# A Mamba block with an FP4 feed-forward part: stacking the half k tile of the down projection, moving the second norm's sums, and a new order of instructions

### What does this kernel compute?

```python
def layernorm(x):                      # over the last axis, eps 1e-5
    return (x - mean(x)) / sqrt(var(x) + 1e-5)

def mamba(x):                          # x (4, 1024, 256), d_inner 512, 16 states, 4 taps
    xi, z = split(x @ W_in.T)          # W_in (1024, 256)
    u = silu(causal_depthwise_conv(xi, conv_w) + conv_b)
    Bm, Cm = split(u @ W_x.T)
    delta = softplus(u @ W_dt.T + b_dt)
    # h_t = exp(delta * A) * h_(t-1) + u_t * (delta * B)_t ;  y_t = h_t . C_t
    y = scan(...) + u * D
    return (y * silu(z)) @ W_out.T

def fp4(x):                            # blocks of 16 along the last axis
    scale = max(max(abs(block)) / 6, 1e-12)
    return nearest of {0, .5, 1, 1.5, 2, 3, 4, 6} to abs(block / scale), * sign * scale

def ffn(x):                            # w_gate, w_up (704, 256), w_down (256, 704)
    xq = fp4(x)
    h = silu(xq @ fp4(w_gate).T) * (xq @ fp4(w_up).T)
    return fp4(h) @ fp4(w_down).T

x = x + mamba(layernorm(x))
x = x + ffn(layernorm(x))
```

### What was edited?

- Down projection: the half k tile holds its 64 rows twice. GpSimd's rescale writes the last 64 values of a chunk twice, all 128 columns are transposed, and VectorE replaces the second copy by its low part; the weights have two copies as well. One matmul with 128 rows then does high by high and low by high of this tile, so a chunk has 17 matmuls where it had 18, and the low tile has 5 k tiles.
- Second norm: VectorE's statistics and aggregate per chunk are left out. The residual addition accumulates the row sum; ScalarE makes the negative mean and the sum of squares about it; GpSimd makes the factors in three operations. The scale is left larger by sqrt(256) and taken back in the FP4 scales.
- Loads: only the identity, 128 columns, is loaded ahead of the input weights; the other constants come behind the first weight pieces, and five that the core does not read are not loaded. Waits on the constants are moved to where they are read.
- Order: each weight piece has its own slot on each engine, where two pieces per slot went through one pattern; the split of the input weights comes ahead of the norm of the first tile on ScalarE; the lists of all engines have a new order.

The diff, cut to its core (of the lists of steps only samples are shown):

```diff
+NORM = float(DM) ** 0.5
...
+NLOAD = CONSTS["q_one"][1]
...
-FIRST_SLOT, LAST_SLOT = -16, 52
+FIRST_SLOT, LAST_SLOT = -25, 48
...
-        hq_lo = sb("hq_lo", [P, FK, P], F32R)
+        hq_lo = sb("hq_lo", [P, FK - 1, P], F32R)
...
+        def scaled(q, n):
+
+            return NORM if q == "x" and n >= WX else 1.0
...
-            sp.dma_start(cst[:], consts).then_inc(consts_in.sem, 16)
+            sp.dma_start(ident, consts[:, 0:P]).then_inc(ident_in.sem, 16)
             sp.dma_start(win_raw, w_in_t).then_inc(win_in.sem, 16)
             sp.dma_start(qsrc["x"][:], w_gu_v[0]).then_inc(wx_in.sem, 16)
             sp.dma_start(qsrc["h"][:], w_down_v[0]).then_inc(wh_in.sem, 16)
+            sp.dma_start(cst[:, P:NLOAD], consts[:, P:NLOAD]).then_inc(consts_in.sem, 16)
             sp.dma_start(wbc_t[:], w_bc_t).then_inc(wproj_in.sem, 16)
             sp.dma_start(wout_t[:], w_out_t).then_inc(wproj_in.sem, 16)
...
             def load_tile(t):
-                sp.wait_ge(*xt_ps[0].done(t.n - 1))
-                sp.wait_ge(*xt_ps[1].done(t.n - 1))
+                sp.wait_ge(*xt_ps.done(t.n - 1))
...
-                if (i := gu_piece(s, 1, 1)) and i.n:
-                    load_gu(i)
-                if (t := tile(s, -3)) and t.n:
+                if s == 8:
+                    load_gu(Piece(4))
+                if (k := chunk(s, 16)):
+                    store(k)
+                if (k := chunk(s, 9)):
+                    load_chunk(k)
+                if s == 4:
+                    load_gu(Piece(2))
+                if s == 11:
+                    load_gu(Piece(8))
+                if s == 13:
+                    load_gu(Piece(9))
+                if s == 7:
+                    load_gu(Piece(3))
+                if (t := tile(s, 3)) and t.n:
...
-                last.then_inc(xt_ps[k].sem, 1)
+                last.then_inc(xt_ps.sem, 1)
 
             def project(t, m, b, first, done):
 
                 if first:
-                    for k in range(KD):
-                        pe.wait_ge(*xn_lo_set[k].done(t.n))
+                    pe.wait_ge(*xn_lo_set.done(t.n))
...
+                        pe.wait_ge(*consts_in.done(0))
...
-                pe.transpose(last, flat(qsum["h"][:])[:, 5 * P:FF], ident).then_inc(done.sem, 1)
+                pe.transpose(last, flat(qsum["h"][:])[:, 5 * P:], ident).then_inc(done.sem, 1)
 
             def chunk_hq(k):
                 pe.wait_ge(*q_done["h"].done(WH + k.n))
-                transpose_hq(tr_b[1], tr_b[0][:, 3 * P:4 * P], tr_b[0][0:FLAST, 2 * P:3 * P], hq_ps)
+                transpose_hq(tr_b[1], tr_b[0][:, 3 * P:4 * P], tr_b[0][:, 2 * P:3 * P], hq_ps)
 
             def down(k):
                 pe.wait_ge(*hq_set.done(k.n))
                 if k.n == 0:
                     pe.wait_ge(*wd_set.done(WH - 1))
-                passes = [(hq_hi, wd_hi), (hq_hi, wd_lo), (hq_lo, wd_hi)]
-                for n, (v, w) in enumerate(passes):
-                    for i in range(FK):
-                        last = pe.matmul(ffn_b[1][:, 0:DM], v[:, i, :], w[:, i, :], start=n == 0 and i == 0,
-                                         stop=n == len(passes) - 1 and i == FK - 1)
+                pe.matmul(ffn_b[1][:, 0:DM], hq_hi[0:FLAST, 0, :], wd_lo[0:FLAST, 0, :], start=True, stop=False)
+                for i in range(1, FK):
+                    pe.matmul(ffn_b[1][:, 0:DM], hq_hi[:, i, :], wd_hi[:, i, :], start=False, stop=False)
+                for i in range(1, FK):
+                    pe.matmul(ffn_b[1][:, 0:DM], hq_hi[:, i, :], wd_lo[:, i, :], start=False, stop=False)
+                pe.matmul(ffn_b[1][:, 0:DM], hq_hi[:, 0, :], wd_hi[:, 0, :], start=False, stop=False)
+                for i in range(1, FK):
+                    last = pe.matmul(ffn_b[1][:, 0:DM], hq_lo[:, i - 1, :], wd_hi[:, i, :], start=False, stop=i == FK - 1)
                 last.then_inc(down_ps.sem, 1)
 
...
 
             def step(s):
-                if (t := tile(s, -11)):
-                    project_bc(t, 1, 0)
-                if (t := tile(s, -10)):
-                    free_t(t.n, db_set)
-                    project(t, ME + 2, 0, False, z_ps[2])
-                if (k := chunk(s, -6)):
-                    free(s, (out_ready, -3), (h_mul[1], -5))
+                if (t := tile(s, -16)):
+                    free_t(t.n, gz_set[0])
+                    project_bc(t, 0, 0)
+                if (t := tile(s, -18)):
+                    free_t(t.n, xn_lo_set)
+                    project(t, 1, 1, False, x_ps[1])
+                if s == -12:
+                    transpose_gu(Piece(11), 1)
+                if (k := chunk(s, -11)):
+                    free(s, (out_ready, -8), (h_mul[1], -10))
                     if k.n == 1:
                         pe.wait_ge(*wd_set.done(1))
...
-            pe.wait_ge(*consts_in.done(0))
...
+            pe.wait_ge(*ident_in.done(0))
...
+            def chunk_mean(k):
+                act.wait_ge(*x1_set.done(k.n))
+                act.activation(x1_mean[:, k.n:k.n + 1], x1_sum[:, k.n:k.n + 1], ACT.Copy, scale=-1.0 / DM).then_inc(mean_set.sem, 1)
+
+            def chunk_squares(k):
+
+                act.wait_ge(*mean_set.done(k.n))
+                if k.n:
+                    act.wait_ge(*stats[1].done(k.n - 1))
+                act.activation(squares[:], xr[k.j][:, k.c, :], ACT.Square, bias=x1_mean[:, k.n:k.n + 1],
+                               accum_out=x1_square[:, k.n:k.n + 1]).then_inc(stats[1].sem, 1)
+
             def chunk_norm(k):
...
             def x_high(t, k):
-                act.wait_ge(*xt_ps[k].done(t.n))
-                act.activation(xn_hi[:, k, :], proj_b[k][:], ACT.Copy).then_inc(xn_hi_set[k].sem, 1)
+                act.wait_ge(*xt_ps.done(t.n, k + 1))
+                act.activation(xn_hi[:, k, :], proj_b[k][:], ACT.Copy).then_inc(xn_hi_set.sem, 1)
...
-                               scale=-1.0 / TIE).then_inc(q_neg[q].sem, 1)
+                               scale=-scaled(q, n) / TIE).then_inc(q_neg[q].sem, 1)
...
             def step(s):
-                if (t := tile(s, -10)):
+                if s == -12:
+                    negate("x", 10)
+                if s == -12:
+                    magnitude("x", 10)
+                if (t := tile(s, -13)):
+                    weigh_u(t, 1)
+                if s == -15:
+                    negate("x", 5)
...
+                if s == -25:
+                    split_win()
...
-            def ln_stats(n, item, src):
-                for c in range(LN_CHUNKS[n]):
-                    last = dve.bn_stats(lns[n][:, c, :], src[:, c, :])
-                last.then_inc(stats[n].sem, 1)
-                dve.wait_ge(*stats[n].done(item, 1))
-                if item:
-                    dve.wait_ge(*lnfac[n].done(item - 1))
-                for c in range(LN_CHUNKS[n]):
-                    last = dve.bn_aggr(lnm[n][:, c, :], lns[n][:, c, :])
-                last.then_inc(stats[n].sem, 1)
-
             def tile_stats(t):
                 dve.wait_ge(*xf_in.done(t.n))
-                ln_stats(0, t.n, xf)
+                for c in range(NC):
+                    last = dve.bn_stats(lns[:, c, :], xf[:, c, :])
+                last.then_inc(stats[0].sem, 1)
+                dve.wait_ge(*stats[0].done(t.n, 1))
+                if t.n:
+                    dve.wait_ge(*lnfac[0].done(t.n - 1))
+                for c in range(NC):
+                    last = dve.bn_aggr(lnm[:, c, :], lns[:, c, :])
+                last.then_inc(stats[0].sem, 1)
 
             def split_win():
                 dve.wait_ge(*win_split.done(0, 1))
...
             def residual(k):
                 dve.wait_ge(*o_ps.done(k.n))
                 dve.wait_ge(*xr_in[k.j][k.c].done(k.t // 2))
-                dve.tensor_tensor(xr[k.j][:, k.c, :], xr[k.j][:, k.c, :], tr_b[1][:, 0:DM], ALU.add).then_inc(x1_set.sem, 1)
-
-            def chunk_stats(k):
-                dve.wait_ge(*x1_set.done(k.n))
-                ln_stats(1, k.n, xr[k.j][:, k.c:k.c + 1, :])
+                dve.scalar_tensor_tensor(xr[k.j][:, k.c, :], tr_b[1][:, 0:DM], 1.0, xr[k.j][:, k.c, :], ALU.mult, ALU.add,
+                                         accum_out=x1_sum[:, k.n:k.n + 1]).then_inc(x1_set.sem, 1)
...
-                dve.tensor_scalar(lim, qmax[q][:].rearrange("p (a b) -> p a b", b=b), TIE / 6.0, TIE * 1e-12,
+                dve.tensor_scalar(lim, qmax[q][:].rearrange("p (a b) -> p a b", b=b), TIE / 6.0, TIE * 1e-12 / scaled(q, n),
...
             def hq_low(k):
                 dve.wait_ge(*hq_hi_set.done(k.n))
-                dve.tensor_tensor(hq_lo[:], by_k(tr[:, HQ_AT:]), hq_hi[:], ALU.subtract).then_inc(hq_set.sem, 1)
+                dve.tensor_tensor(hq_lo[:], by_k(tr[:, HQ_AT + P:]), hq_hi[:, 1:, :], ALU.subtract)
+                dve.tensor_tensor(hq_hi[FLAST:, 0, :], tr[FLAST:, HQ_AT:HQ_AT + P], hq_hi[FLAST:, 0, :], ALU.subtract).then_inc(hq_set.sem, 1)
...
+                if (k := chunk(s, -12)):
```

(179 more changed lines are left out.)

786 lines of the change are left out of this document (436 added, 350 removed).

### What does the profiler show before the change?

The page is one execution under the profiler, slowest core; times in us unless marked ns, Lnnn a source line. Parts: engine busy times, 40 slices in busy tenths (PEclk is TensorE's granted clock), DMA queues, the critical chain, the costliest instruction groups (busy, mean ns, idle before and its releaser), DMA issues.

```text
span 577.5 us, 10630 instructions
## 1 busy us (share of the span) xinstructions
PE 526.7 (91%) x3318; PEld 468.2 (81%) x3318; DVE 504.7 (87%) x1185; ACT 349.6 (61%) x788; POOL 275.1 (48%) x373
## 2 busy tenths in 40 slices
PE   1667778999999999999999999999999999999885
PEld 1455568879988898989988898889888998899774
DVE  5889897999799988998799979999899879888873
ACT  4367657755696448755785558745865577345331
POOL 1255535634465346634564345633763426644641
PEclk9976999999999999999999999999999999999997
DMA  7120210100000100010000100010000000000000
GB/s 277 54 80 20 73 38 1 46 2 8 12 20 19 56 19 19 19 54 13 20 10 19 56 20 19 19 56 20 19 10 18 21 10 20 20 27 11 20 11 27
DMA packets 16232, 18.55 MB, mean 32 GB/s; under 512 B 1584, under 2 KB 15536, under 8 KB 15920
## 3 DMA queue, kind: packets, MB, share of 16 engines
q1 hardware_dynamic: 16176, 17.87, 9.6%
HBM read 13.67 MB, written 4.19 MB: 31 GB/s over the span
## 4 chain that ended last, share of the span: by engine, by line
PE 75%; DVE 11%; issue 7%; ACT 6%; POOL 1%; ACTq 0%; DVEq 0%; POOLq 0%
PE ffn L481 18%; PE proj L392 13%; PE ffn L503 12%; PE tr L464 8%; PE proj L406 5%; PE y L448 4%; PE tr L456 2%; PE tr L488 2%; PE tr L423 2%; DVE u L1004 2%; PE tr L432 1%; PE tr L434 1%; PE tr L470 1%; ACT hq_hi L818 1%; PE y L450 1%
## 5 line engine op out<-in xcount | busy, mean ns | idle before, releaser
L1437 POOL TENSOR_TENSOR xq_sum<-xq_sum,xq_neg 128x256 f32<-128x256 f32 x44 | 36.6, 831 | 149.4 <-DVE xq_sum L1162 84.8
L812 ACT ACTIVATE sg<-ffn 128x256 f32<-128x256 f32 (+1 forms) x96 | 34.4, 359 | 89.4 <-PE ffn L481 89.2
L1431 POOL TENSOR_TENSOR hq_nrm<-hq_src,hq_inv 128x704 f32<-128x704 f32 x34 | 50.4, 1483 | 48.2 <-DVE hq_inv L1140 48.2
L1004 DVE SCALAR_TENSOR_TENSOR u<-proj,prm,u 128x511 f32<-128x511 f32 (+2 forms) x96 | 70.5, 734 | 2.1 <-ACT u L670 1.6
L1437 POOL TENSOR_TENSOR hq_sum<-hq_sum,hq_neg 128x704 f32<-128x704 f32 x34 | 48.0, 1411 | 35.6 <-DVE hq_sum L1162 35.6
L481 PE MATMUL ffn<-wgu_hi,xq_hi 128*128 128x512 f32 (+1 forms) x192 | 62.0, 404 | 0.8 <-DVE wd_lo L1190 0.8
L464 PE MATMUL tr<-wout_t,yg 128*128 128x256 f32 x256 | 61.0, 381 | 0.0
L392 PE MATMUL proj<-xn_hi,win_hi 128*128 128x512 f32 x128 | 45.4, 437 | 13.9 <-DVE u L1004 4.9
L481 PE MATMUL ffn<-wgu_hi,xq_lo 128*128 128x512 f32 (+1 forms) x192 | 56.5, 375 | 0.0
L481 PE MATMUL ffn<-wgu_lo,xq_hi 128*128 128x512 f32 (+1 forms) x192 | 56.4, 375 | 0.0
L464 PEld LDWEIGHTS tr<-wout_t,yg 128*128 128x128 f32 x256 | 46.2, 190 | 5.0
(11 more groups left out here) (167 smaller groups left out, 1540.8 us busy)
## 6 DMA issues: line engine op xcount, KB each, us to landing
xf<-in_x SPq DMA_DIRECT2D x8, 512.0 KB, 3.7
xr<-in_x SPq DMA_DIRECT2D x32, 128.0 KB, 2.1
out<-xr SPq DMA_DIRECT2D x32, 128.0 KB, 1.7
xq_src<-in_w_gu SPq DMA_DIRECT2D x12, 128.0 KB, 2.0
cst<-in_consts SPq DMA_DIRECT2D x1, 1176.0 KB, 6.4
u<-in_w_in_t SPq DMA_DIRECT2D x1, 1024.0 KB, 8.4
hq_src<-in_w_down SPq DMA_DIRECT2D x2, 352.0 KB, 5.8
wout_t<-in_w_out_t SPq DMA_DIRECT2D x1, 512.0 KB, 9.4
```

The lines of the kernel that those rows point to most:

```text
L812: act.activation(sg[:, 256 * g:256 * g + GW[g]], ffn_b[g % 2][:, 0:GW[g]], ACT.Silu).then_inc(sg_set[g].sem, 1)
L1004: dve.scalar_tensor_tensor(dst, proj_b[b][:, 0:TILE - i], param("conv_w")[:, k:k + 1], dst, ALU.mult, ALU.add).then_inc(conv[m].sem, 1)
L1431: pool.tensor_tensor(qnrm[q][:], qsrc[q][:], qinv[q][:].unsqueeze(2).broadcast_to([P, QSH[q], BLK]), ALU.mult).then_inc(q_norm[q].sem, 1)
L1437: pool.tensor_tensor(qsum[q][:], qsum[q][:], qneg[q][:].unsqueeze(2).broadcast_to([P, QSH[q], BLK]), ALU.mult).then_inc(q_done[q].sem, 1)
```

### How fast was the old version?

| what | value |
|---|---|
| median time of three runs | 581.49 us |
| the profiled execution, its time | 579.32 us |
| its span on the core | 577.5 us |
| busy: TensorE matmul (PE) / weight load (PEld) | 526.7 us (91%) / 468.2 us (81%) |
| busy: VectorE (DVE) / ScalarE (ACT) / GpSimd (POOL) | 504.7 us (87%) / 349.6 us (61%) / 275.1 us (48%) |
| mean granted TensorE clock | 0.975 |
| chain that ended last, by engine | PE 75%, DVE 11%, issue 7%, ACT 6% |
| of that chain, the down projection's matmuls | 12% |

### Faster or slower?

Run time went up by 5.0%.

| | before | after |
|---|---|---|
| median time | 581.55 us (4 runs, 579.51 to 583.28) | 609.19 us (4 runs, 607.97 to 616.58) |
| ratio | 1 | 1.0503, 95% interval 1.0412 to 1.0594 |
| span of the profiled execution | 577.5 us | 606.1 us |
| mean granted TensorE clock | 0.975 | 0.972 |

What follows compares the result with a forecast made beforehand. The prediction took TensorE to bound the middle of the run. From 579.5 us it subtracted 4 us for matmuls, 2.5 us at the start and 1.5 us in the filling, giving 571.5 us, range 563 to 581 us.

Steps and rivals of the forecast that it cites:

- TensorE bounds the middle, so what VectorE saves is worth nothing there: Middle, 200 to 400 us: TensorE busy 198.6 of 200 us, so dropping VectorE's two second-norm statistics operations buys no time.
- 18 matmuls become 17, worth 4 us: Down projection, each chunk: one matmul fewer, 32 in all, worth 3.9 to 4.9 us, taken as 4 us gained.
- 2.5 us at the start: Start, before the first projection: smaller first load and earlier split let weights' low part run beside the norm, 2.5 us gained.
- 1.5 us in the filling: Filling stretch: VectorE's fewer operations and the separately placed weight pieces may give about 1.5 us.
- The drain at the end I leave unchanged: Drain at the end of the run: no gain or loss counted.
- The strongest way to the other side: TensorE's queue waits for second norm, 0.4 us per chunk, or weight pieces, 1 us: about 589 us; slower by over 1%: 0.11.

### Why was the prediction wrong?

The prediction said 571.5 us. It counted a gain of 8 us from 579.5 us, which is the fastest of the four runs before; against their median of 581.55 us that is 10 us. The kernel took 609.19 us.

**The main cause is two costs that the prediction did not count.** First, the stacked half tile leaves one matmul of 64 rows in each chunk, high by low, between matmuls of 128 rows. Around it the starts move apart: the stretch of the down projection takes 2.61 us with it and 2.24 us with the same matmul over 128 rows, 0.37 us in each of 32 chunks, 11.8 us. With that matmul alone over 128 rows the changed kernel took 598.37 us; with one matmul per chunk cut to 64 rows the kernel before took 593.03 us in place of 580.86. Second, the new order put VectorE's small scan-start steps beside long operations of GpSimd and directly ahead of steps that TensorE waits for. The two products took 1.75 and 1.27 us in place of 0.67 and 0.21 us, in VectorE's new order; with that order kept and GpSimd's two z factors made to wait, they took 0.67 and 0.20 us. The third such step, the low part, took 0.80 us in the changed kernel, but 1.84 us beside GpSimd's rescale as soon as the products were put back. With all three in their old places, and 128 rows, the kernel (the mended kernel below) took 583.89 us, 1.0059 of the kernel before (1.0021 to 1.0098). Of the 27.6 us lost, 10.8 us go with the 64 rows alone and 14.5 us more with the three VectorE steps put back; with the two products put back first (599.82 us), the 128 rows are worth 6.1 us (593.71 us).

The profiled executions show where the loss lies. From the final addition of the first chunk to that of the 21st, and from there to the end (windows: PE, PEld, DVE, ACT, POOL, granted clock, DMA), first the kernel before, then the changed one:

```profile
142.77:459.60 316.83, 314.40 (x2050) 284.98 (x2049) 289.91 (x678) 206.23 (x458) 159.33 (x211) 1.00 0.08 24
459.60:577.50 117.90, 105.94 (x692) 95.41 (x690) 91.39 (x206) 55.17 (x129) 55.05 (x68) 0.97 0.06 19
```

```profile
142.98:480.90 337.92, 326.64 (x2031) 287.37 (x2030) 302.46 (x678) 224.28 (x518) 167.77 (x210) 0.98 0.08 23
480.90:606.10 125.20, 109.91 (x681) 96.70 (x679) 93.18 (x209) 61.85 (x150) 58.30 (x70) 0.96 0.06 19
```

The full part takes 21.1 us more, the drain 7.3 us, the start 0.2 us. In the full part TensorE's idle time grows from 2.4 to 11.3 us, and the clock falls from 1.00 to 0.98; by an estimate, 2% of its 326.64 busy us, that is 6 to 7 us.

**"TensorE bounds the middle, so what VectorE saves is worth nothing there": the bound was right, what followed from it was not enough.** TensorE was busy for 198.54 of 200 us (the prediction wrote 198.6). But VectorE was hardly freed: in the mended kernel it is busy for 182.54 of the same 200 us, before for 182.58; among its new operations are the low part of the stacked tile (9.4 us in the whole run) and the reading of the row sums (2.6 us). And the new order of VectorE's list stood in the sum at nothing, as if room on the average meant that the order does not matter. That step fails. VectorE runs its list in order, and a delay of about 2 us in front of one multiplication that TensorE waits for came through in six of the eight tiles: 12.1 us of waits for it in the changed kernel, one wait in the drain among them. The average room of an engine says nothing on the moment at which another engine needs it. Behind four of these six waits the granted clock also fell, to a mean of 0.66 to 0.72 over the next 4 us, so those cost more than their length; behind the other two it stayed at 1.00.

**"18 matmuls become 17, worth 4 us": the sign was wrong, since one of the 17 has another form.** The busy time of a group divided by its count (0.153 us) and the chain's share (0.12 us) put the gain at 3.9 to 4.9 us; between starts a matmul is 0.12 us here, and the measured gain with all rows at 128 is 0.11 us per chunk, 3.5 us. That term was nearly right. The 64-row slice was in the diff, and its 0.37 us was not in the sum; the whole is a loss of 0.26 us per chunk, 8.3 us in place of the 4 us gained. A rule that may fit stands in the Trainium skill ("TensorEngine Tiling (Array Packing)", section Key Properties): changing the tiling mode drains TensorE. The starts agree with a drain into and out of that matmul; that the 64-row slice counts as another mode is not seen in a trace, only the time.

**"2.5 us at the start": nothing came.** The overlap that was forecast is there, the weights' low part at 10.89 us beside the norm at 10.76 us. But the split, put ahead of the norm on ScalarE, began at 8.94 us when the weights had landed and took 1.91 us, and the norm, whose factors were ready at 8.52 us, began at 10.76 us in place of 8.79 us. Behind the norm stand the transposes and the high and low parts of the activations, 3.5 us from its end to the first projection, which started at 16.37 us in place of 16.44 us. The prediction counted what the split of the weights no longer holds up, and not what stands behind the norm.

**"1.5 us in the filling": nothing came.** The final addition of the first chunk starts at 143.0 us; before it was 142.8 us. No run separates this term.

**"The drain at the end I leave unchanged": it got longer.** From the final addition of the 21st chunk to the end, 117.9 us became 125.2 us, and 122.7 us in the mended kernel. The prediction gave no reason for the zero, though the changed steps stand in every chunk of the drain too.

**The strongest way to the other side was named in kind, with the wrong cause.** It was TensorE's queue waiting in every chunk for the second norm, 589 us. Waits did come, at about 12 us in all, but from the scan-start steps and once a tile. TensorE's waits for the rounded input of the gate projection, which is what the second norm leads to, were 3.9 us after and 3.6 us before, and with the norm still on ScalarE the mended kernel is 0.6% over the kernel before (1.0% at the upper end of the interval).

**What stays open** is this 0.6%, and the 3.5 us that the matmul left out should have won besides. In the full part of the pipeline the mended kernel is not slower than the kernel before (62.9 to 63.5 us for four chunks, against 63.2 to 63.6; 0.5 us less over 20 chunks, where the matmul left out would give 2.2 us). The difference lies in the drain, and within it in the last four chunks: up to the final addition of the 28th chunk the two kernels take the same 87 us from that of the 21st. The last 41 us of the mended kernel, and the last 41 us of the kernel before (windows: PE, PEld, DVE, ACT, POOL, granted clock, DMA):

```profile
540.00:581.30 41.30, 27.55 (x152) 24.30 (x150) 23.20 (x48) 10.12 (x24) 13.64 (x14) 0.83 0.05 17
```

```profile
536.00:577.50 41.50, 31.07 (x191) 27.16 (x189) 26.21 (x55) 12.32 (x29) 16.17 (x17) 0.90 0.06 20
```

TensorE has more idle time there (13.8 us against 10.4) and a lower clock (0.83 against 0.90). Whether the rescale and the low part in two operations each, the way over ScalarE, or the order does that, was not separated.

### What carries over to other kernels?

Count a matmul of fewer rows among full ones by the distances between starts, not by its own duration: where zero rows can be had, one full form throughout may be faster than less work. Before moving a small VectorE step with two operands in SBUF, look at what GpSimd does at that time and which step behind it TensorE waits for; a place in the order is also a place beside another engine. Before two steps of an in-order queue change places, add up what stands behind each of them, and ask which is ready first.

### What did the runs show of the hardware?

- A single 64-row matmul (256 columns) between full ones: the four starts from the transpose ahead of it are 0.20, 0.31, 0.22 and 0.12 us apart (medians over the chunks), 0.86 us in all; with 128 rows 0.03, 0.20, 0.12 and 0.12 us, 0.47 us in all. The kernel before shows the same pair without and with its one 64-row matmul.
- VectorE's small multiplications of two tensors in SBUF stood still in these traces while GpSimd's z factors ran. The product that started at 372.99 us ended at 374.74 us, 0.54 us behind the end of GpSimd's z_lo at 374.20 us; the one of 0.21 us that started at 374.67 us ended at 375.94 us, 0.08 us behind the end of z_hi at 375.86 us. The Trainium skill says this ("SBUF — State Buffer", sections Who interferes with whom and Summary: rules for kernel authors): a VectorE instruction with two SBUF inputs contends with a GpSimd instruction that reads SBUF, and the second to start is held until the first is done. The trace agrees, and GpSimd was held as well: z_hi, which started at 374.15 us while the first product ran, took 1.71 us, and 1.27 us in the tile where it started behind the end of that product (108.99 us).
